# A Mamba-2, MLP and mixture-of-experts layer on eight cores: the MLP's second product in three float32r passes, and the orders of all engines redone

## What was changed

- `mlp_down` becomes a split product: ACT rounds `mo` (the weights, 1024 x 256) to a high part in two pieces, POOL makes the low part, ACT and DVE make the high and the low part of the transposed hidden values, and TensorE makes three float32r passes of 256 columns for each of the eight tiles, in one bank.
- The output: DVE multiplies both halves, then adds both; the first half is stored from ACT's queue, the second from SP's.
- The opening: DVE subtracts the mean from both halves of x ahead of the reciprocal root; then DVE scales one half and ACT the other.
- Unit 2 of x is a plain float32 product, placed ahead of "bc".
- The lists of all engines and the banks are reordered. Among the moves: on TensorE unit 5 goes up, units 6 and 7 and z's quads 0 and 2 go down, and the last seven tiles of the experts' down product go from ahead of the MLP to behind its first product. One of the opening's warm-up matmuls is dropped (13 to 12).

The diff, cut: the bank table and the middle of the lists of DVE, ACT and POOL are left out.

```diff
-WARM = (13, 2)
+WARM = (12, 2)
 RING = 5
 
...
-SPLIT_UNITS = (2, 3, 4, 5, 6, 7)
+SPLIT_UNITS = (3, 4, 5, 6, 7)
...
-        mhT = x_state[:, 0:INTER].rearrange("p (m t) -> p m t", m=MT)
+        mhT_hi = sb_over(x_state_at, "mhT_hi", [P, MT, P], F32R)
+        mhT_lo = sb_over(xdt_at, "mhT_lo", [P, MT, P], F32R)
+
+
+        mo_hi = sb_over(wgu_at + (2 * GUB + MIB) * 4, "mo_hi", [P, MT, HID], F32R)
+        mo_lo = sb_over(wz_at + DIN * 4, "mo_lo", [P, MT, HID], F32R)
...
-            for half in range(2):
-                cols = slice(half * P, half * P + P)
-                reached(sp, "out_ready", half + 1)
-                sp.dma_start(out[:, cols], out_sb[:, cols]).then_inc(stored, 16)
+            reached(sp, "out_ready", 2)
+            sp.dma_start(out[:, P:HID], out_sb[:, P:HID]).then_inc(stored, 16)
...
+                for i in (OWN, PRE):
+                    made(dve.tensor_scalar(xr[:, i, :], x_sb[:, i, :], mean_var[:, i, 0:1], None, ALU.subtract), "centred")
                 made(dve.tensor_scalar(var4[:, 2:3], mean_var[:, OWN, 1:2], EPS, None, ALU.add), "var_ready")
                 made(dve.tensor_scalar(var4[:, 3:4], mean_var[:, OWN, 1:2], 1.0 + EPS, EPS * EPS, ALU.mult, ALU.add), "var_ready")
                 reached(dve, "rstd_ready")
-                for i in (PRE, OWN):
-                    made(dve.tensor_scalar(xr[:, i, :], x_sb[:, i, :], mean_var[:, i, 0:1], rstd4[:, i:i + 1], ALU.subtract, ALU.mult), "normed")
+                reached(dve, "centred", 2)
+                made(dve.tensor_scalar(xr[:, PRE, :], xr[:, PRE, :], rstd4[:, PRE:PRE + 1], None, ALU.mult), "normed0")
...
-            def result(half):
+            def low_mlp_hidden(n):
+                reached(dve, "mht_high", n + 1)
+                pb = bank[FILLS[("mht", n)][0]]
+                place = (t[:, 2 * n:2 * n + 2, :].rearrange("p m t -> p (m t)") for t in (mhT_lo, mhT_hi))
+                lo, hi = place
+                is_free(dve.tensor_tensor(lo, pb[:, 0:256], hi.bitcast(F32), ALU.subtract), ("mht", n))
+
+            def result():
                 await_read(dve, "down")
                 reached(dve, "xg_step", 2)
-                cols = slice(half * P, half * P + P)
-                pb = await_full(dve, ("mdown", half))
-                made(dve.tensor_tensor(out_sb[:, cols], pb[:, 0:P], gm[:, cols], ALU.mult), "mlp_step")
-                reached(dve, "mlp_step", half + 1)
-                made(dve.tensor_tensor(out_sb[:, cols], out_sb[:, cols], xg[:, cols], ALU.add), "out_ready")
+                pb = await_full(dve, "mdown")
+                for half in range(2):
+                    cols = slice(half * P, half * P + P)
+                    made(dve.tensor_tensor(out_sb[:, cols], pb[:, cols], gm[:, cols], ALU.mult), "mlp_step")
+                for half in range(2):
+                    cols = slice(half * P, half * P + P)
+                    reached(dve, "mlp_step", half + 1)
+                    made(dve.tensor_tensor(out_sb[:, cols], out_sb[:, cols], xg[:, cols], ALU.add), "out_ready")
 
             normalise()
+            place_xr()
             own_ratio()
-            place_xr()
...
             fold_squares()
+            expert_hidden(4)
             variance_g()
+            low_mi(0, 0)
             residual()
-            low_mi(0, 0)
+            low_mi(0, 1)
             place_x1()
-            low_mi(0, 1)
+            variance_1()
             low_mi(1, 0)
-            variance_1()
             low_mi(1, 1)
             mlp_hidden(0)
             mlp_hidden(1)
-            result(0)
-            result(1)
+            low_mlp_hidden(0)
+            low_mlp_hidden(1)
+            low_mlp_hidden(2)
+            low_mlp_hidden(3)
+            result()
...
+            def store_half():
+                reached(act, "out_ready")
+                act.dma_start(out[:, 0:P], out_sb[:, 0:P]).then_inc(stored, 16)
+
             def begin():
                 act.dma_start(x_sb[:, OWN, :], x[OWN]).then_inc(loaded_x[OWN], 16)
                 act.dma_start(pack_b[:], pack_b_in).then_inc(loaded_b, 16)
                 act.preload_act_table_set("natural_log_exp_and_others")
+                reached(act, "rstd_ready")
+                reached(act, "centred")
+                made(act.activation(xr[:, OWN, :], xr[:, OWN, :], ACT.Copy, scale=rstd4[:, OWN:OWN + 1]), "normed1")
+
+            def exponent_a():
...
             def mlp_hidden_t(n):
                 pb = await_full(act, ("mht", n))
-                is_free(act.activation(mhT[:, 2 * n:2 * n + 2, :].rearrange("p m t -> p (m t)"), pb[:, 0:256], ACT.Copy), ("mht", n))
+                made(act.activation(mhT_hi[:, 2 * n:2 * n + 2, :].rearrange("p m t -> p (m t)"), pb[:, 0:256], ACT.Copy), "mht_high")
+
+            def high_part_mo(half):
+                act.wait_ge(loaded_mo, 16)
+
+                await_full(act, ("up", 3))
+                await_full(act, ("up", 4))
+                tiles = slice(half * MT // 2, (half + 1) * MT // 2)
+                act.activation(mo_hi[:, tiles, :], mo_sb[:, tiles, :], ACT.Copy).then_inc(high_mo, 1)
...
             square(3)
-            hidden_t(3)
             high_part_mi(0, 0)
             high_part_mi(0, 1)
             square_x1()
-            hidden_t(2)
             place_x1()
             high_part_mi(1, 0)
             high_part_mi(1, 1)
             mlp_silu(0)
+            high_part_mo(0)
+            high_part_mo(1)
+            mlp_hidden_t(0)
+            hidden_t(3)
+            hidden_t(2)
             mlp_silu(1)
-            mlp_hidden_t(0)
+            mlp_hidden_t(1)
             silu_experts()
-            mlp_hidden_t(1)
             mlp_hidden_t(2)
             mlp_hidden_t(3)
+            store_half()
...
+            def low_part_mo(half):
+                pool.wait_ge(high_mo, half + 1)
+                tiles = slice(half * MT // 2, (half + 1) * MT // 2)
+                pool.tensor_tensor(mo_lo[:, tiles, :], mo_sb[:, tiles, :], mo_hi[:, tiles, :].bitcast(F32), ALU.subtract).then_inc(split_mo, 1)
...
             def mlp_down(n):
+                pb = await_free(pe, "mdown")
+                reached(pe, "mht_high", n + 1)
+                pe.wait_ge(split_mo, n // 2 + 1)
+                for t in (2 * n, 2 * n + 1):
+                    for i, w in enumerate((mo_hi, mo_lo)):
+                        pe.matmul(pb[:, 0:HID], mhT_hi[:, t, :], w[:, t, :], start=(t == 0 and i == 0), stop=False)
                 await_read(pe, ("mht", n))
-                pe.wait_ge(loaded_mo, 16)
-                for half in range(2):
-                    pb = await_free(pe, ("mdown", half))
-                    for t in (2 * n, 2 * n + 1):
-                        ins = pe.matmul(pb[:, 0:P], mhT[:, t, :], mo_sb[:, t, half * P:half * P + P], start=(t == 0), stop=(t == MT - 1))
-                    if n == 2 * MBLK - 1:
-                        is_full(ins, ("mdown", half))
+                for t in (2 * n, 2 * n + 1):
+                    ins = pe.matmul(pb[:, 0:HID], mhT_lo[:, t, :], mo_hi[:, t, :], start=False, stop=(t == MT - 1))
+                if n == 2 * MBLK - 1:
+                    is_full(ins, "mdown")
...
             project_x(1)
+            project_x(2)
             project_x("bc")
-            project_split_x(2)
             cumulate()
             project_split_x(3)
             expert_block(1)
-            gate_z(0)
+            project_split_x(5)
             gate_z(1)
             project_split_x(4)
+            gate_z(0)
             expert_block(0)
             transpose_x(0)
-            project_split_x(5)
             transpose_x(1)
             hidden_t(0)
-            gate_z(2)
+            match_bc()
+            expert_block(3)
+            carried(0)
             project_split_x(6)
-            match_bc()
+            carried(1)
             project_split_x(7)
-            carried(0)
-            expert_block(3)
-            carried(1)
             heads_out(0)
             expert_block(2)
             transpose_x(2)
+            heads_out(1)
             gate_z(3)
-            heads_out(1)
+            gate_z(2)
+            carried(2)
             transpose_x(3)
-            carried(2)
-            project_out(0)
             expert_block(4)
-            carried(3)
             heads_out(2)
             hidden_t(1)
+            carried(3)
+            project_out(0)
             project_out(1)
             heads_out(3)
-            hidden_t(3)
             project_out(2)
-            hidden_t(2)
             experts_down(range(0, 4))
             project_out(3, range(0, 2))
             sum_squares()
             project_out(3, range(2, 4))
             experts_down(range(4, 7))
             transpose_x1()
-            experts_down(range(7, FT))
+            hidden_t(3)
+            hidden_t(2)
             mlp_in(0, 0, ("mg", 0))
             mlp_in(0, 1, ("mu", 0))
             mlp_in(1, 0, ("mg", 1))
             mlp_hidden_t(0)
+            mlp_in(1, 1, ("mu", 1))
```

(142 more changed lines are left out.)

3 lines of the change are left out of this document (2 added, 1 removed).

## The program it belongs to

```python
xn = layernorm(x)                                  # x: 4 sequences of 256 tokens, 256 channels
def attn(xn):
    u = rmsnorm(xn, ln1)
    z, xBC, dt = split(u @ in_proj.T)              # 2048, 2048 + 2*64, 32
    xBC = silu(causal_conv4(xBC) + conv_b)         # per channel, 4 taps
    dt = softplus(dt + dt_bias);  A = -exp(A_log)
    # for every token: h = exp(A*dt)*h + dt*x*B ; y = h.C + D*x     (32 heads of 64, state 64)
    h = rmsnorm(y * silu(z), mnorm) @ out_proj.T
    x1 = xn + h
    gate, up = split(rmsnorm(x1, ln2) @ mlp_in.T)  # 1024 each
    return x1 + (silu(gate) * up) @ mlp_out.T      # 1024 -> 256: the "second product"
def experts(xn):                                   # 8 experts of 176, the best 2 by sigmoid scores, and a shared one of 352
    return shared(xn) + sum(w_e * expert_e(xn))
out = x + attn(xn) * silu(experts(xn))
```

## Baseline

| | |
|---|---|
| time, median of 3 runs (lowest to highest) | 86.27 us (86.27 to 88.17) |
| the profiled execution's own time | 86.44 us |
| its span, slowest core (all cores) | 84.6 us (82.8 to 84.6) |
| PE busy | 78.9 us (93%) |
| PE weight loads busy | 64.4 us (76%) |
| DVE busy | 55.9 us (66%) |
| ACT busy | 53.4 us (63%) |
| POOL busy | 44.6 us (53%) |
| moved by DMA | 19.02 MB, mean 225 GB/s |
| granted TensorE clock, mean of the core | 1.000 |

### One profiled run, no edit

One profiled execution on the slowest core, in us unless ns is written; L12 is line 12 of the kernel. 1 busy time (PEld: TensorE's weight loads), 2 busy tenths in 40 slices (PEclk: granted clock), 3 DMA queues, 4 the chain that ended last, 5 costly groups with the idle time before them and its releaser, 6 DMA issues.

```text
span 84.6 us, 1562 instructions; the slowest of 8 cores (82.8 to 84.6 us)
## 1 busy us (share of the span) xinstructions
PE 78.9 (93%) x504; PEld 64.4 (76%) x504; DVE 55.9 (66%) x134; ACT 53.4 (63%) x122; POOL 44.6 (53%) x44
## 2 busy tenths in 40 slices
PE   6988996999989999997999999999999999999960
PEld 2336876868976899885777999688788988788950
DVE  0454738379994597696999979978355399542140
ACT  2303369489989969596985992399968094216300
POOL 0078439600067907498977998988990200604200
PEclk9999999999999999999999999999999999999999
DMA  1979999999998999999999998999951000000002
GB/s 37 178 249 315 301 320 343 324 322 357 325 339 343 256 140 211 245 290 415 404 339 320 350 298 303 319 333 368 326 202 50 0 0 0 0 0 0 8 0 66
DMA packets 4408, 19.02 MB, mean 225 GB/s; under 512 B 496, under 2 KB 1456, under 8 KB 3248
## 3 DMA queue, kind: packets, MB, share of 16 engines
q1 hardware_dynamic: 4016, 18.64, 70.5%
q10 hardware_dynamic: 384, 0.28, 1.1%
HBM read 18.75 MB, written 0.16 MB: 224 GB/s over the span
## 4 chain that ended last, share of the span: by engine, by line
PE 53%; DMA 31%; DVE 4%; SPq 2%; issue 2%; POOL 2%; ACT 1%; ACTq 0%; DVEq 0%
DMA m<-decay_rows 13%; DMA wx_sb<-in_wx 10%; PE bank L1061 9%; DMA decay_rows<-decay_t 8%; PE bank L1118 8%; PE bank L1136 7%; PE bank L1099 5%; PE bank L1153 4%; PE bank L1172 4%; PE bank L1089 3%; PE bank L1073 2%; PE bank L1156 2%; PE bank L1050 2%; DVE acc L357 2%; PE bank L1109 2%
## 5 line engine op out<-in xcount | busy, mean ns | idle before, releaser
L357 DVE SCALAR_TENSOR_TENSOR acc<-bank,pack_b,acc 128x255 f32<-128x255 f32 (+2 forms) x36 | 14.9, 472 | 1.6 <-ACT acc L684 1.6
L912 POOL TENSOR_TENSOR acc<-acc,last_tap 128x506 f32<-128x506 f32 x6 | 7.6, 1266 | 11.6 <-DVE acc L357 11.5
L1061 PE MATMUL bank<-wgu_sb,xr 128*128 128x352 f32 x40 | 13.0, 467 | 0.6 <-DVE acc L357 0.6
L917 POOL TENSOR_TENSOR m<-m,s_own 128x512 f32<-128x512 f32 x8 | 10.1, 1277 | 2.0 <-DVE m L373 2.0
L1061 PEld LDWEIGHTS bank<-wgu_sb,xr 128*128 128x128 f32 x40 | 7.3, 190 | 4.2 <-DVE acc L357 0.7
L373 DVE TENSOR_TENSOR_SCAN m<-m,bank 128x512 f32<-128x512 f32 x8 | 9.6, 1208 | 1.3 <-DMA m<-decay_rows 1.3
L684 ACT ACTIVATE acc<-bank,pack_b 128x256 f32<-128x256 f32 x16 | 8.8, 565 | 0.7 <-POOL acc L912 0.7
L906 POOL TENSOR_TENSOR wx_lo<-wx_sb,wx_hi 128x512 fp32r<-128x512 f32 x6 | 7.7, 1283 | 3.0 <-ACT wx_hi L757 2.9
L1118 PE MATMUL bank<-wo_sb,cp 128*128 128x256 f32 x32 | 7.8, 382 | 0.0
L1029 PE MATMUL bank<-xr_hi,wx_hi 128*128 128x256 f32 x24 | 6.8, 305 | 1.1 <-POOL wx_lo L906 0.8
L1050 PE MATMUL bank<-xrT,wz_sb 128*128 128x128 f32 x64 | 7.6, 275 | 0.0
(11 more groups left out here) (143 smaller groups left out, 168.2 us busy)
## 6 DMA issues: line engine op xcount, KB each, us to landing
wgu_sb<-in_wgu SPq DMA_DIRECT2D x5, 704.0 KB, 15.5
wz_sb<-in_wz SPq DMA_DIRECT2D x2, 1024.0 KB, 15.6
m<-decay_rows SPq DMA_DIRECT2D x2, 1024.0 KB, 14.0
wo_sb<-in_wo SPq DMA_DIRECT2D x2, 1024.0 KB, 21.3
mi_sb<-in_mi SPq DMA_DIRECT2D x2, 1024.0 KB, 24.7
wd_sb<-in_wd SPq DMA_DIRECT2D x1, 1792.0 KB, 28.2
wx_sb<-in_wx SPq DMA_DIRECT2D x3, 512.0 KB, 9.1
cp<-decay_rows SPq DMA_DIRECT2D x2, 512.0 KB, 12.5
```

Of the source, the lines that this page charges most:

```text
L357: ins = dve.scalar_tensor_tensor(a, pb[:, jj * SEQ:jj * SEQ + SEQ - s], conv_w[:, tile, TAPS - 1 - s:TAPS - s], a, ALU.mult, ALU.add)
L912: made(pool.tensor_tensor(place, place, last_tap_place(unit)[:, :, TAPS - 1:SEQ], ALU.add), "last_tap_ready")
L917: made(pool.tensor_tensor(m[:, d, :, :], m[:, d, :, :], s_own[:].unsqueeze(1).to_broadcast([P, 4, P]), ALU.mult), "m_ready")
L1061: ins = pe.matmul(pb[:, 0:BLK], xnT[:, k, :], w[:, gu, k, :], start=(k == 0), stop=(k == KH - 1))
```

## On the chip

New time over old: 1.031, so slower.

The changed kernel is slower: 90.19 us in the median of four executions (88.91 to 92.83) against 86.27 us before. The ratio is 1.031, with a 95% interval of 1.025 to 1.038. It leaves out the executions in which one die was much slower than the other, so it compares about 88.9 us with 86.2 us: 2.7 us more. 84.5 us had been forecast.

What follows compares the result with a forecast made beforehand. The prediction took TensorE, through its work and few holes, to bound the kernel. From 86.3 us it took 0.3 (work), 1.2 (holes), 0.2 (opening) and 0.1 (stores) to reach 84.5 us, range 83.1 to 86.2 us.

Steps and rivals of the forecast that it cites:

- TensorE sets the end, so what counts is its work and the holes in it: Whole kernel: TensorE, busy 78.9 of 84.6 us, sets the end; from 38.5 us the waits are almost only its work.
- Net work 0.3 us less: TensorE's work: second product in passes 0.6 to 0.8 us less, float32 unit 2 0.4 us more; net about 0.3 us.
- Holes of 1.2 us closed: TensorE's waits: the 0.8 us for unit 2's low part counted whole, those of 0.6 and 0.3 us on DVE half.
- the wait for the low part: TensorE's wait at unit 2 of x for its low part: 0.8 us, taken to go with unit 2 in float32.
- the 0.6 us near 38 us: A TensorE wait on DVE of 0.6 us that the new order can close, counted at half.
- Side by side saves 0.2 us in the opening: Opening: two scalings, 0.74 us in sequence, save 0.3 us side by side; late small weights leave about 0.2 us.
- Two queues save 0.1 us: End: the two output stores, issued one behind the other in 0.87 us, save about 0.1 us on two queues.
- The rival: Middle or end: waits for scanned decays or POOL's MLP weight pieces open 2 us holes, 86.8 us; slower by over 2%: 0.07.

Runs made afterwards that it cites:

- the front's first half: The kernel before with the changed lists only up to the first transpose of the experts' hidden values on TensorE; 91.47 to 98.24 us.
- the second half of the new front: The kernel before with the changed lists only from behind that first transpose to the last scan product, old tail; 87.20 to 88.47 us.

## Afterwards

### Why the prediction was wrong

The forecast was 84.5 us, faster by 1.8 us; measured were about 88.9 us, slower by 2.7 us. The main cause is the new tail (all that stands behind the last scan product), which the forecast did not walk through: the old front with the new tail alone took 87.97 us against 85.79 us, and its cores at full clock 85.5 us against 83.55 us. The second is the lowered clock: in the changed kernel, pairs of cores at a mean clock of 0.94 had a median span of 86.5 us, those at full clock 85.45 us, and the slowest core sets the time. The front, with both tails, brought it on; why it does is open.

**"TensorE sets the end, so what counts is its work and the holes in it."** Right as a reading of the kernel before, and the step that failed: it was applied to the holes that were there, not to those that a new order makes. The experts' last seven tiles, 3.0 us of TensorE's work that waited for nothing, covered the time from x1 to the scale of the hidden values. The change took them away from there and gave two parts of the MLP's first product one bank. The scale was ready at 72.2 us, as before at 72.4 us; TensorE came 1.4 us too early and waited. With the banks exchanged that wait was gone, but 0.8 us of waiting for ScalarE stood one step later, and the cores at full clock got 0.6 us shorter (84.9 against 85.45 us). From the sum of squares to DVE's start on the result the changed kernel takes 2.9 us longer (18.7 against 15.8 us). Beside the 1.4 us, 0.46 us of it are a root of GpSimd that now runs beside DVE's long subtraction, and 0.61 us two transposes that stood ahead of the sum before: they are moved and not added, and the old front with the new tail reaches the sum at 63.9 us in the median of its cores, against 64.5 us. The cheaper passes take 0.6 us off. The other way goes the end: DVE used to start on the first half of the result 0.3 us ahead of TensorE's last record, as that half had a bank of its own, and now starts 0.5 us behind it.

**"Net work 0.3 us less."** Right for TensorE's own work, but little of it reached the end. Three passes for the second product were to save 0.6 to 0.8 us. With a plain float32 product put back in the changed kernel, TensorE took 18.78 us from the sum of squares to its last record, against 18.20 us with the passes: 0.6 us. But DVE started on the result 0.51 us after that record with the passes and 0.13 us after it without them, so that the cores at full clock had 85.7 us against 85.45 us, 0.2 to 0.3 us. Unit 2 in float32 took 1.73 us (6.29 us for 28 records against 4.56 us for 20), against 1.5 us for the passes: 0.2 us dearer, not 0.4.

**"Holes of 1.2 us closed."** Mis-sized for the kernel as a whole. They were read from core 7, the slowest one. Other cores had 0 to 0.7 us of the wait for the low part, not 0.8, and none of the 0.6 us near 38 us. The wait did go. But the new front has a wait of its own: the first scan product takes the bank of a carried product, which DVE frees only when a transfer has landed at 38.6 us; that cost 1.3 us on core 3, 0.6 on core 5 and nothing on core 0. In all, the new front with the old tail had cores at full clock of 83.35 us against 83.55 us: 0.2 us instead of the 1.4 us forecast for holes and opening. A part of what it gained is lost at the very end. In its trace TensorE reached the sum of squares at 63.9 us in the median of the cores, against 64.5 us before, but from DVE's start on the result to the end of the span it took 3.35 to 3.93 us, against 3.11 to 3.29 us; its two stores took about 2.0 us from issue to landing, against 1.5 to 1.7 us.

**"Side by side saves 0.2 us in the opening."** Not seen. From the first scaling to the first product of dt it takes 1.87 us now (5.37 to 7.24 us, core 0), and took 1.90 us (5.34 to 7.24 us, core 7). ScalarE's half alone takes 0.51 us, where both on DVE took 0.74. Where a core comes to that product 0.3 us earlier, as core 0 does (7.24 against 7.55 us), it no longer waits behind the warm-up product that was dropped.

**"Two queues save 0.1 us."** About right: from DVE's start on the result to the end of the span it was 3.15 us (80.25 to 83.4, core 3) and is 3.03 us (83.27 to 86.3); over all cores it was 3.11 to 3.29 us and is 2.88 to 3.14 us. But the old front with the new tail had 3.04 to 3.36 us, no gain.

**The rival.** As the strongest way to the other side it named waits of 2 us "in the middle or at the end", for the scanned decays and for GpSimd's low parts of the MLP's weights, and 86.8 us. The kind was right, the places were not: GpSimd's low parts of `mo` came in time (done at 78.6 us, the product began at 79.4 us), and the scanned decays were no wait. It got a chance of 0.07 for a loss of over 2%.

**The clock** was in no step. In the kernel before it was 1.0 on every core, with TensorE at 93%; that a denser or reordered front would lose it can't be read from that trace.

### What to carry to other kernels

When a block that waits for nothing is moved, ask what it had been covering, and walk the chain from the last input to the next bank in the new order, with durations: a hole at 100% busy is made, not found. Read holes from all cores, not from the slowest, before their closing is counted as gain. And where all cores run TensorE nearly without a hole, look at the granted clock of every core over several executions, and run the kernels to be compared on one chip: here the clock fell in 15 of 16 executions of kernels with the new front on one chip, and in 1 of 21 on another, where that front ran only with a hole in it.

### What the runs showed of the hardware

- A pair of neighbouring cores falls from 1.0 to 0.81 of full clock while TensorE is busy, within 1 us of each other, and stays there to the end: at 57.9 to 58.9 us in the three traces of kernels with the whole new front in which it fell, and near 46.5 us in the one with the front's first half. In a note in Part 1 of *TensorE: Matmul & The Clock Gate* of the Trainium skill, a limiter takes a whole die to 13/16, 0.81, when three of its cores run dense matmuls. The level agrees with the trace; that it takes the whole die does not: in the changed kernel cores 4 and 5 fell and 6 and 7 did not. And the kernel before had all eight cores at 1.0 with TensorE at 93%. The measurement decides.
- A GpSimd operation on one column takes 0.58 us alone and 1.48 to 2.61 us beside DVE subtractions of two float32 tiles of 128x1024. On the cores at full clock it ends 0.42 to 0.44 us after DVE's last (66.91 after 66.47, 72.15 after 71.73, 72.37 after 71.95 us). On the two cores of the changed kernel at the lowered clock it took 1.53 us beside two subtractions and ended 0.42 us after the first of them (70.79 after 70.37 us, core 4); there TensorE had no wait for the silu. *GPSIMD Engine Reference* of the Trainium skill, "1. Specifications", says that its SBUF interfaces are shared with VectorE and that DVE instructions with two SBUF inputs contend; the rows fit that. It was read from the traces, not tested by moving the operation.
- In the changed kernel DVE began on the result 0.5 us after TensorE's last record (82.76 to 83.27 us, core 3), and with the banks exchanged too; in the old front with the new tail, whose result code is the same, 0.14 us after it (82.02 to 82.16 us, core 0). Each value holds on all eight cores. No row tells why.
- The two stores of the result, both from SyncE's queue, land 1.5 to 1.7 us after issue in the kernel before, and about as fast with the second half of the new front or with unit 2 in float32 alone. In every traced kernel that joins the new opening to that old ending they take 1.8 to 2.2 us, on three chips. No row tells why.
